# Scores, row maxima and exponentials moved further ahead, and short dense products set inside long ones, in a fused transformer block

## What was changed

The order of the dense products is new, with short ones (G, DN0, DN1, T1a, T1b, T2a, T2b) put between the halves or thirds of long ones, and T1a, T1b ahead of T2a, T2b; the bank of each product is now given by a table. Scores of a group of four heads are issued at slots 3, 7, 11, ... five slots ahead of the group's first transposes (before: three), row maxima follow in pairs in that slot and the next, exponentials run four slots ahead (before: two), and the values stand right behind the scores. The dealing of relu, accumulation and norm work to slots is moved along, and the first norm has a buffer `xn1` of its own.

```diff
@@ -25,23 +25,30 @@
-DENSE = [("OP0", 4, 86), ("QK0", 8, 43), ("G", 1, 53), ("QK1", 8, 43), ("DN0", 1, 86), ("OP1", 4, 86), ("DN1", 1, 86),
-         ("V1", 4, 86), ("QK2", 8, 43), ("T2a", 1, 44), ("QK3", 8, 43), ("T2b", 1, 44), ("V2", 4, 86),
-         ("T1a", 1, 44), ("UP", 4, 43), ("T1b", 1, 44)]
-ORDER = [name for name, _, _ in DENSE]
-ATOMS = {name: atoms for name, atoms, _ in DENSE}
-PER_BANK = len(DENSE) // 2
+DENSE = [("OP0", 4, 86), ("QK0", 8, 43), ("QK1", 4, 43), ("G", 1, 53), ("QK1", 4, 43), ("OP1", 2, 86), ("DN0", 1, 86),
+         ("OP1", 2, 86), ("V1", 2, 86), ("DN1", 1, 86), ("V1", 2, 86), ("QK2", 4, 43), ("T1a", 1, 44), ("QK2", 4, 43),
+         ("V2", 2, 86), ("T1b", 1, 44), ("V2", 2, 86), ("QK3", 2, 43), ("T2a", 1, 44), ("QK3", 3, 43), ("T2b", 1, 44),
+         ("QK3", 3, 43), ("UP", 4, 43)]
+
+BANKS = (("OP0", "QK1", "DN0", "V1", "T1a", "V2", "T2a", "T2b"), ("QK0", "G", "OP1", "DN1", "QK2", "T1b", "QK3", "UP"))
+ORDER = [name for items in zip(*BANKS) for name in items]
+ATOMS = {name: sum(n for other, n, _ in DENSE if other == name) for name in ORDER}
+PER_BANK = len(BANKS[0])
 PRO = (5, 4)
 def attention_weight(i):
-    return {0: 44, 1: 103 + (33 if i % 8 == 1 else 195), 2: 44, 3: 0}[i % 4]
+    return {0: 44, 1: 33 if i % 8 == 1 else 0, 2: 44, 3: 103 + (195 if i % 8 == 3 else 0)}[i % 4]
 def share_out():
     total = sum(attention_weight(i) for i in range(SLOTS)) + sum(a * w for _, a, w in DENSE)
-    todo = [(name, atom, w) for name, atoms, w in DENSE for atom in range(atoms)]
+    todo, count = [], dict.fromkeys(ORDER, 0)
+    for name, atoms, w in DENSE:
+        for _ in range(atoms):
+            todo.append((name, count[name], w))
+            count[name] += 1
     slots, end, spent = [[] for _ in range(SLOTS)], {}, 0
     for i in range(SLOTS):
         spent += attention_weight(i)
@@ -63,16 +70,24 @@
     return table
-RELU_AT = [1 + j // 2 for j in range(8)]
+RELU_AT = [0, 1, 1, 2, 3, 4, 5, 5]
+ACC_AT = [1, 2, 2, 4, 4, 5, 6, 6]
 SUMS = ("OP0", "DN0", "OP1", "DN1")
+
+
+def aside(i):
+
+    return i + 1 if i % 4 == 3 and i < SLOTS - 1 else i
+
+
 ACT_SLOTS = at_slots(*((END[x], x) for x in ORDER if x[0] in "TQV"),
                      *((RELU_AT[j], f"U{j}") for j in range(8)))
-DVE_SLOTS = at_slots(*((8 * q + 6, f"I{q}") for q in range(QUADS)), *((8 * q + 6, f"N{q}") for q in range(QUADS)),
-                     *((END[x], x) for x in ("OP0", "G", "DN0", "OP1", "DN1", "UP")), (END["OP1"] + 2, "LN2"),
-                     (END["OP1"] + 5, "X2"), (END["OP1"] + 7, "LN1"), (END["T2b"] + 1, "X1"),
-                     *((RELU_AT[j] + 1, f"A{j}") for j in range(8)))
+DVE_SLOTS = at_slots(*((8 * q + 6, f"I{q}") for q in range(QUADS)), *((8 * q + 4, f"N{q}") for q in range(QUADS)),
+                     *((ACC_AT[j], f"A{j}") for j in range(8)),
+                     *((aside(END[x]), x) for x in ("OP0", "G", "DN0", "OP1", "DN1", "UP")),
+                     (9, "LN1"), (13, "X1"), (aside(END["OP1"] + 2), "LN2"), (aside(END["OP1"] + 5), "X2"))
 POOL_SLOTS = at_slots(*((8 * q + 6, f"K{q}") for q in range(QUADS)), *((END[x] + 1, x) for x in SUMS),
-                      (END["OP1"] + 3, "LN2"), (END["OP1"] + 8, "LN1"))
+                      (10, "LN1"), (END["OP1"] + 3, "LN2"))
 TURNS = []
@@ -138,6 +153,7 @@
         x2 = sb("x2", [P, 2, 2, D])
         tmp = sb("tmp", [P, 2, D])
         xn = sb("xn", [P, 2, D])
+        xn1 = sb("xn1", [P, 2, D])
         stats = sb("stats", [P, 2, 6])
         mv = sb("mv", [P, 2, 2])
         var = sb("var", [P, 2])
@@ -221,8 +237,8 @@
                 return 0 if self.first and self.k else 2
             def item(self, name, back=0):
-                i = ORDER.index(name)
-                return i % 2, self.n(PER_BANK, PRO[i % 2] + i // 2 - PER_BANK * back)
+                bk = 0 if name in BANKS[0] else 1
+                return bk, self.n(PER_BANK, PRO[bk] + BANKS[bk].index(name) - PER_BANK * back)
             def ready(self, name, back=0):
                 bk, v = self.item(name, back)
@@ -355,7 +371,7 @@
                 def value(v):
                     return sp.to_reg(v)
-                scored = value(s.n(GROUPS, 1))
+                scored = value(s.n(GROUPS, 3))
                 normalized = value(s.n(4, 2))
                 rows2 = sp.snap((s.p * 2 + (s.k + 2)) % NC * CH)
                 summed, rows_out = value(s.n(4, 4 + CREDIT_ADD)), sp.snap((s.p * 2 + (s.k + NC - 2)) % NC * CH)
...
@@ -564,7 +580,7 @@
                 modulate(d_bank[1 - half], ht[:, 1, :, :], half, SA, CA, 1, dense_free[1 - half])
             act.wait_ge(setup_dve, SETUP_DVE)
             opening = Step(act, 0, 0, True, False, 0, {})
-            for i in range(2):
+            for i in range(4):
                 exp(opening, i)
             def tail(s, m):
@@ -617,7 +633,7 @@
                 for i in range(SLOTS):
                     if i % 2 == 0:
                         evac(s, i // 2)
-                    exp(s, i + 2)
+                    exp(s, i + 4)
                     if i % 8 == 1:
                         tail(s, i // 8)
                     for name in ACT_SLOTS.get(i, ()):
...
@@ -758,7 +774,7 @@
                                          accum_out=negm[:, tile, h:h + 1]).then_inc(m_ready, 1)
             opening = Step(dve, 0, 0, True, False, 0, {})
-            for i in range(3):
+            for i in range(6):
                 rowmax(opening, i)
             def inverse(s, q):
@@ -804,14 +820,14 @@
                 o_par = (s.k + 1) % 2
                 if name == "LN1":
                     dve.wait_ge(x_loaded[s.k], s.base(16) + 32)
-                    stats_of((s, 3), xin[:, s.k, :, :])
+                    stats_of((s, 2), xin[:, s.k, :, :])
                 elif name == "LN2":
                     dve.wait_ge(add_done, s.n(4, SUMS.index("OP1") + 1 + CREDIT_ADD))
-                    stats_of((s, 2), x2[:, o_par, :, :])
+                    stats_of((s, 3), x2[:, o_par, :, :])
                 elif name == "X1":
-                    normalized((s, 3), xin[:, s.k, :, :], s.ready("T2b"))
+                    normalized((s, 2), xn1, xin[:, s.k, :, :], s.ready("OP0"))
                 elif name == "X2":
-                    normalized((s, 2), x2[:, o_par, :, :], s.ready("OP1"))
+                    normalized((s, 3), xn, x2[:, o_par, :, :], s.ready("OP1"))
                 elif name in SUMS:
                     summand(s, name)
                 elif name == "UP":
@@ -831,7 +847,12 @@
             def step(s):
                 for i in range(SLOTS):
-                    rowmax(s, i + 3)
+                    if i % 4 == 3:
+                        rowmax(s, i + 5)
+                        rowmax(s, i + 6)
+                    elif i % 4 == 0:
+                        rowmax(s, i + 6)
+                        rowmax(s, i + 7)
                     for name in DVE_SLOTS.get(i, ()):
                         job(s, name)
...
@@ -892,7 +913,7 @@
             columns(3, 2)
             columns(4, 3)
-            def transpose_xn(bk, half):
+            def transpose_xn(bk, half, xn=xn):
                 for i in range(2):
                     for t in range(2):
                         kd = 2 * half + i
@@ -964,14 +985,19 @@
             pe.wait_ge(w_loaded, 16 * W_LOADS)
             pe.wait_ge(setup_dve, SETUP_DVE)
             scores(Step(pe, 0, 0, True, False, 0, {}), 0)
+            pe.wait_ge(m_ready, 4)
+            scores(Step(pe, 0, 0, True, False, 0, {}), 1)
             pe.wait_ge(const_done, ZEROED)
             pe.matmul(pv_bank[:, :], vp[:, 0, :], wqkv[:, 0, 0:D], start=True, stop=True)
             def next_scores(s, u):
                 waits = [(m_ready, s.n(SLOTS, 4 * u))]
+                if u == 2:
+
+                    waits.append(s.taken("QK3", 1))
                 if u == GROUPS:
-                    waits += [s.taken("QK1"), s.taken("QK3"), (keys_moved, s.n(16, 16))]
+                    waits += [s.taken("QK2"), (keys_moved, s.n(16, 16))]
                     if s.place() == 0:
                         waits.append((prefix_moved, s.b * 16 + 16))
                 wait_apart(pe, *waits)
@@ -1035,11 +1061,11 @@
                     elif name in ("OP0", "OP1"):
                         pe.wait_ge(o_ready, s.n(QUADS, int(name[2]) + CREDIT_O))
                     elif name[0] == "T":
-                        pe.wait_ge(xn_ready, s.n(4, 6 if name[1] == "2" else 8))
+                        pe.wait_ge(xn_ready, s.n(4, 8 if name[1] == "2" else 6))
                     elif name == "DN0":
                         pe.wait_ge(*s.taken("G"))
                 if name in ("T1a", "T2a", "T1b", "T2b"):
-                    ins = transpose_xn(bank_, "ab".index(name[2]))
+                    ins = transpose_xn(bank_, "ab".index(name[2]), xn if name[1] == "2" else xn1)
                 elif name.startswith("QK"):
                     ins = project_qk(bank_, (s.k + 1) % 2, int(name[2]), atom)
                 elif name == "V1":
@@ -1063,9 +1089,9 @@
```

(18 more changed lines are left out.)

## What the kernel has to compute

```python
x = L0_attn_x                                   # [8, 2048, 512]
mod = (_silu(L0_c) @ L0_wmod).reshape(8, 6, 1, -1)
sa, ca, ga, sb, cb, gb = (mod[:, i] for i in range(6))
...
h = _layernorm(x) * (1 + ca) + sa
q, k, v = jnp.split(h @ w_qkv.T, 3, axis=-1)    # 16 heads of 32
# a query sees the 16 prefix keys and the last 256 keys up to itself
o = softmax(where(mask, q @ k.T / sqrt(32), -1e9)) @ v
x = x + ga * (o @ w_out.T)
h = _layernorm(x) * (1 + cb) + sb
s = h @ Win + bin_                              # [.., 64]
g = einsum('btmh,mh->btm', relu(s[..., None] * W1 + b1), W2) + b2
return x + gb * (g @ Wout + bout)
```

## Where the time went without the edit

| what | value |
| --- | --- |
| time, median of 3 runs (lowest to highest) | 3998.12 us (3994.3 to 4000.59) |
| the profiled execution: time, span | 3997.03 us, 3995.2 us |
| mean granted TensorE clock, share of full speed | 0.991 |
| busy: VectorE (DVE), ScalarE (ACT), GpSimd (POOL) | 59%, 61%, 37% of the span |
| TensorE in the chain that ended last | 80%; issue 9%, DVE 6%, ACT 4% |
| projection matmuls for q and k (L906), x4160 | 1047.6 us busy |
| transposes of probabilities (L990), x3968 | 624.2 us busy |
| scores (L938), x16416 | 399.1 us busy |

### Its profile

The page is one execution under the profiler, slowest core; times in us unless marked ns, Lnnn a source line. Parts: engine busy times, 40 slices in busy tenths (PEclk is TensorE's granted clock), DMA queues, the critical chain, the costliest instruction groups (busy, mean ns, idle before and its releaser), DMA issues.

```text
span 3995.2 us, 128731 instructions
## 1 busy us (share of the span) xinstructions
PE 3745.4 (94%) x45177; PEld 2455.0 (61%) x45177; DVE 2342.6 (59%) x7641; ACT 2432.2 (61%) x6842; POOL 1466.9 (37%) x4039
## 2 busy tenths in 40 slices
PE   8999999999999999999999999999999999999997
PEld 6666656666666666656656666666666666566664
DVE  4655655565565665656656555655656655565564
ACT  2666656666666666666666566665666666566564
POOL 3343433333333333333433333333333334334342
PEclk9999999999999999999999999999999999999998
DMA  4111111101111111101011111111111011111110
GB/s 148 44 33 34 44 40 34 45 34 34 51 34 34 38 34 45 37 31 44 34 40 44 34 34 50 34 34 45 33 40 44 31 37 34 43 41 34 34 44 22
DMA packets 103441, 162.03 MB, mean 41 GB/s; under 512 B 14081, under 2 KB 46849, under 8 KB 102738
## 3 DMA queue, kind: packets, MB, share of 16 engines
q1 hardware_dynamic: 102738, 153.05, 11.3%
HBM read 84.31 MB, written 34.64 MB: 30 GB/s over the span
## 4 chain that ended last, share of the span: by engine, by line
PE 80%; issue 9%; DVE 6%; ACT 4%; DVEq 0%; POOL 0%; ACTq 0%; DMA 0%; POOLq 0%; SPq 0%
PE d_bank L906 15%; PE d_bank L910 12%; PE pt_bank L990 11%; PE d_bank L914 11%; PE s_bank L938 9%; PE pv_bank L1019 8%; PE d_bank L917 3%; PE d_bank L924 3%; PE d_bank L899 3%; PE pv_bank L1022 2%; ACT probs L549 2%; DVE acc L789 2%; PE pt_bank L1000 1%; PE pt_bank L998 1%; ACT h2t L527 1%
## 5 line engine op out<-in xcount | busy, mean ns | idle before, releaser
L612 ACT ACTIVATE pts<-pt_bank 128x512 f32<-128x512 f32 (+1 forms) x1024 | 595.3, 581 | 1248.6 <-PE pt_bank L990 1226.3
L906 PE MATMUL d_bank<-ht,wqkv 128*128 128x256 f32 x4160 | 1047.6, 385 | 71.2 <-ACT qt L537 69.9
L549 ACT ACTIVATE probs<-probs,negm 128x272 f32<-128x272 f32 (+1 forms) x2050 | 1035.7, 507 | 38.7 <-DVE negm L756 37.0
L482 POOL TENSOR_SCALAR_AFFINE_SELECT pts<-pts 128x256 f32<-128x256 f32 x896 | 366.0, 408 | 1874.4 <-ACT pts L612 1874.4
L906 PEld LDWEIGHTS d_bank<-ht,wqkv 128*128 128x128 f32 x4160 | 741.8, 191 | 291.6 <-issue 122.4
L738 DVE COPY_PREDICATED s_bank<-beyond,s_bank 128x512 f32<-128x512 int8 x448 | 311.8, 696 | 954.5 <-PE s_bank L938 954.1
L756 DVE CUSTOM_DVE_ANT_0 probs<-s_bank,mask_none 128x272 f32<-128x272 f32 x1664 | 684.1, 434 | 78.7 <-issue 21.8
L990 PE MATMUL pt_bank<-ident,probs 128*128 128x128 f32 x3968 | 624.2, 279 | 75.7 <-ACT probs L549 42.3
L990 PEld LDWEIGHTS pt_bank<-ident,probs 128*128 128x128 f32 x3968 | 460.5, 141 | 359.1 <-issue 295.7
L484 POOL TENSOR_SCALAR_AFFINE_SELECT pts<-pts 128x256 f32<-128x256 f32 x1024 | 433.5, 423 | 282.0 <-ACT pts L612 282.0
L910 PE MATMUL d_bank<-wqkv,ht 128*128 128x512 f32 x1032 | 524.8, 611 | 0.8
(11 more groups left out here) (100 smaller groups left out, 3800.8 us busy)
## 6 DMA issues: line engine op xcount, KB each, us to landing
xin<-in_x SPq DMA_DIRECT2D x66, 512.0 KB, 4.4
x<-in_x SPq DMA_DIRECT2D x66, 512.0 KB, 3.6
out<-x SPq DMA_DIRECT2D x66, 512.0 KB, 2.8
kw<-kw SPq DMA_DIRECT2D x64, 512.0 KB, 3.5
gab<-scr_g SPq DMA_DIRECT2D x8, 512.0 KB, 4.9
wqkv<-in_w_qkv_t SPq DMA_DIRECT2D x1, 3072.0 KB, 19.5
wo<-in_wmod SPq DMA_DIRECT2D x1, 1024.0 KB, 5.7
x<-in_wmod SPq DMA_DIRECT2D x1, 1024.0 KB, 7.8
```

Of the source, the lines that this page charges most:

```text
L482: pool.affine_select(out=pair[:, :, FAR, :], in_=pair[:, :, DIAG, :], compare_op=ALU.is_ge, fill=0.0, base=-1, pattern=[[0, 2], [-1, P]], ...
L549: act.activation(probs[:, h, lo:KEPT], probs[:, h, lo:KEPT], ACT.Exp, scale=-1.0, bias=negm[:, tile, h:h + 1], accum_out=sums[:, tile, h:h ...
L612: act.activation(pts[:, h:h + 2, lo:3, :], pt_bank[:, :].rearrange("p (a b n) -> p a b n", a=2, b=2)[:, :, lo - 1:2, :], ACT.Copy).then_in ...
L906: return pe.matmul(bk[:, gi * CH:(gi + 1) * CH], wqkv[:, k, col:col + P], ht[:, par, k, :], start=k == 0, stop=k == KD - 1)
```

## Forecast, written ahead of the run

TensorE was taken to bound the kernel, with about 250 us of idle to win. From 3998 us, 172 us of ended waits came off and 45 us of new waits went on: 3871 us, predicted as 3870, range 3805 to 3965 us.

## Measured

The kernel now needs 2.4% less time.

The changed kernel takes 3901.91 us (median of 4 runs, 3898.6 to 3903.44) against 3998.37 us before (also 4 runs), a ratio of 0.9759 with a 95% interval of 0.9742 to 0.9776: 96 us faster.

A forecast was written before the change was run, and what follows sets the result against it.

The forecast's parts named there:

- TensorE's three waits: TensorE waits behind the eviction of qt (69.9 us), row maxima (59.8) and exponentials (42.3): nearly all of 172 us should end.
- the wait behind row maxima: Scores waiting on row maxima, 59.8 us: should end because a group's row maxima finish three slots before the next scores.
- the wait behind qt: Projections waiting on qt's eviction, 69.9 us: should end with four QK1 atoms and a group of scores between QK0 and G.
- new waits: New TensorE waits at UP, V2 and T2a: estimated at some 0.7 us a step, 45 us over 64 steps.
- UP needs the modulated result: At UP, after T2b and three QK3 atoms: waiting for ScalarE's modulation, 0.3 to 0.8 us in each step.
- The price of cover: Four projection atoms were taken to last 1.13 us, against 1.02 us for the modulation.
- the waits it feared at V2 and T2a: V2 behind T1a and T2a behind V2, covered by about a microsecond: may together cost as much again as UP's wait.
- The way to a slower kernel: Evictions queued behind paired row maxima free banks late: 3.5 us more each step, some 4050 us; chance of slower 0.11.

## Looking back

### Why the prediction was right in direction and range, and where its sum was off

The main cause of the measured 96 us is the lead of scores, row maxima and exponentials over the transposes of the probabilities. With these, the values, their normalization and VectorE's emptying of banks put back to their old slots and the new order kept, the kernel took 4032.85 us; so on the new order the lead is worth 131 us. Without it the transposes waited 75 us for ScalarE, with it not at all. With the lead on the old order of the dense products the kernel took 3916.73 us, 82 us less than before, and the new order gives another 15 us on top. The new order without the lead made the kernel 34 us slower than before. Both of these runs kept the new dealing of relu, accumulation and norm work to slots; what that is worth by itself, no run shows.

That TensorE's three waits would go was right, nearly to the number. It had waited 69.9 us behind ScalarE's eviction of the projected queries (qt), 59.8 us behind row maxima and 42.3 us behind exponentials, 172 us together; in the changed kernel 1.9 us of these remain. The reasons that the prediction gave hold in part. It put the end of the wait behind row maxima down to their lead, but with scores and row maxima at their old slots, and two of VectorE's accumulations now behind the row maxima that the scores need, the scores waited 2.7 us. It put the end of the wait behind qt down to four matmuls of the next projection and a group of scores between; with the lead on the old order that wait was gone too, with the group of scores there but not the four matmuls.

How much of the 172 us is kept was mis-sized. The prediction put 45 us for new waits and came to 3871 us, a gain of 127; one new wait alone took 84.0 us, the waits for which the profile shows no releaser ("issue") grew by 13.2 us, and the kernel took 3901.91 us. That the sum is only 31 us off is in part luck: TensorE's busy time fell by 18.4 us in the middle stretch and a further wait of 8.1 us went, and neither was in the sum.

The step that failed is the one on new waits: "UP needs the modulated result", 0.3 to 0.8 us in each step (UP is the first feed-forward product, its input modulated by ScalarE). UP does wait, in each of the 64 steps, but for its bank and not for the modulation. It follows QK3, a projection, in the same bank of PSUM with nothing between, and the trace shows TensorE idle for 1.31 us until ScalarE has emptied that bank, while the modulation was over before QK3 ended. The bank table in the diff shows it: QK3 and UP are neighbours in the second bank and in the order. When only the last of QK3's eight matmuls was moved ahead of a group of transposes and UP behind a group of scores, with ScalarE's eviction of QK3 set ahead in its queue, the wait vanished and the kernel took 3779.8 us, 122 us less. When V2, another projection, was split around the end of QK3 instead, with the products around it moved, the wait at UP went, but 89.2 us came up at T1b, a group of transposes that then followed the projection QK2 in one bank with nothing between, and the kernel took 3922.4 us. The Trainium skill, in "Perfetto Trace Analysis", section "Optimizing Tensor Performance", says that matmul groups should rotate through the banks, so that emptying one overlaps the next group's matmuls; the trace agrees, with 84.0 us of waits at the one pair that stands in one bank with nothing between.

The price of cover was misread as well. The prediction took 1.13 us for four projection atoms (single matmuls), from a row of four instructions; an atom is two instructions, and four atoms last 1.89 us. So the short products inside the long ones had more cover than it thought, and this erred the other way: the waits it feared at V2 and T2a are not in the trace.

It also treated the two halves of the change as separate terms. The runs showed otherwise: with the lead on the old order 119 us of other waits for accumulation and banks stood in place of the three; with the new order and no lead the waits of the transposes for ScalarE grew from 52 to 75 us. The way to a slower kernel that the prediction named, a bank emptied late behind paired row maxima, showed only in the run with the lead on the old order, with 44.7 us at the output projection. The effects of the halves, each with the new dealing in it, 82 us faster and 34 us slower, add up to 48 us faster; together they are 96 us.

### What to carry to other kernels

With accumulators in two banks, go through the order of the products and ask of each pair of neighbours in one bank what stands between them on TensorE; if that is shorter than the wait for the emptying engine's queue and the eviction together, the pair stalls in every iteration. Nine long products one after the other around a loop cannot alternate over two banks, so one pair needs a stretch of other work between, here the transposes and scores that were there anyway. A new order of one part and a new lead of another should be run apart as well as together, since each can lose or hide what the other wins; and what else both runs keep, here the new dealing of VectorE's and ScalarE's work, needs a run of its own before the halves get all the credit.

### What the runs showed of the hardware

TensorE's busy time holds part of its stalls. In the middle stretch the same products counted 3664.4 us busy before, 3646.0 us in the changed kernel and 3625.6 us with UP moved behind the scores. Around one pause the row showed 1.31 us of idle where 1.49 us were lost against the same product without a pause. The Trainium skill, in "Perfetto Trace Analysis", section "Tensor Engine Instruction (MATMUL, LD_WEIGHTS)", says that the end of a matmul in the trace is computed and not observed; these numbers fit that, and a gain worked out from rows of idle alone came out too small here. By estimate from that one pause, 195 waits before (64, 66 and 65 in the three large rows) and 64 after make 131 x 0.18 = 24 us of hidden stall, where 18.4 us were measured. The estimate does not size the other runs: with UP moved, 64 waits fewer make 12 us, where 20.4 us were measured, and with the lead on the old order 17 waits fewer than before make 3 us, where the busy time of the middle stretch, 3644.0 us, is also 20.4 us below that of before. So it is shown at one pause that busy time holds a part of a stall, but not how much in each.
